# Attention: layernorm moments on ScalarE with accumulated sums, scores over four row groups at once, 71 expert tiles

**Trace summary.** One profiled execution on the slowest core, in us unless ns is written; L12 is line 12 of the kernel. 1 busy time (PEld: TensorE's weight loads), 2 busy tenths in 40 slices (PEclk: granted clock), 3 DMA queues, 4 the chain that ended last, 5 costly groups with the idle time before them and its releaser, 6 DMA issues. The chain is left out here.

```text
span 1488.1 us, 22261 instructions
## 1 busy us (share of the span) xinstructions
PE 1384.2 (93%) x7575; PEld 883.5 (59%) x7577; DVE 834.3 (56%) x1710; ACT 539.0 (36%) x1103; POOL 329.1 (22%) x357
## 2 busy tenths in 40 slices
PE   5999999988999899999999999679999999899996
PEld 2556666664565466666666666335666554477774
DVE  3999999984554122222222222257777855677774
ACT  4435555423011022222222222043444532457675
POOL 2224444410475000000000000533220000144444
PEclk9999999987999999999999999899999999999999
DMA  4545554625622011111111111312110000000001
GB/s 154 189 154 175 173 171 169 202 90 182 231 96 75 15 43 49 42 46 46 42 49 42 45 46 35 117 47 82 61 29 1 1 0 11 1 1 15 28 16 57
DMA packets 68242, 112.65 MB, mean 76 GB/s; under 512 B 8768, under 2 KB 53952, under 8 KB 64064
## 3 DMA queue, kind: packets, MB, share of 16 engines
q1 hardware_dynamic: 62016, 94.78, 19.2%
q0 software_dynamic: 6144, 16.79, 3.5%
HBM read 79.82 MB, written 31.72 MB: 75 GB/s over the span
## 5 line engine op out<-in xcount | busy, mean ns | idle before, releaser
L1582 POOL DMA_INDIRECT m_got<-outs,slot x64 | 61.2, 956 | 570.6 <-POOLq L1964 462.9
L987 DVE TENSOR_TENSOR ro_h<-ro_bB,ro_sl 128x512 f32<-128x512 f32 x72 | 49.8, 692 | 225.1 <-PE ro_bB L936 225.1
L480 DVE TENSOR_TENSOR_SCAN a_dcy<-a_gbc,a_ident 128x2048 f32<-128x2048 f32 x32 | 141.8, 4431 | 11.1 <-DMA a_gbc<-gd 7.0
L1936 POOL TENSOR_TENSOR q_hr<-q_hf,q_hr 128x512 fp32r<-128x512 f32 x64 | 83.9, 1322 | 287.7 <-ACT q_hr L1777 287.7
L931 PE MATMUL ro_bA<-Win,ro_xT 128*128 x288 | 138.2, 603 | 0.6 <-issue 0.6
L943 PE MATMUL ro_bO<-Wout,ro_hT 128*128 x576 | 136.2, 379 | 0.9 <-DVE ro_hT L980 0.9
L943 PEld LDWEIGHTS ro_bO<-Wout,ro_hT 128*128 128x128 f32 x576 | 109.4, 190 | 46.2 <-issue 35.0
L936 PE MATMUL ro_bB<-Wsw,ro_xT 128*128 x288 | 136.4, 596 | 0.0
L980 DVE COPY ro_hT<-ro_bH 128x512 f32<-128x512 f32 x72 | 49.8, 691 | 102.8 <-PE ro_bH L916 102.8
L967 ACT ACTIVATE ro_yo<-ro_bO 128x256 f32<-128x256 f32 x72 | 27.6, 384 | 207.9 <-PE ro_bO L943 207.9
L574 POOL TENSOR_TENSOR a_qk<-a_eb,a_rb 128x512 f32<-128x512 f32 x32 | 64.9, 2027 | 164.6 <-ACT a_eb L379 164.2
(11 more groups left out here) (246 smaller groups left out, 2518.3 us busy)
## 6 DMA issues: line engine op xcount, KB each, us to landing
a_gbc<-gd SPq DMA_DIRECT2D x32, 1024.0 KB, 4.8
rows<-a_zero SPq DMA_DIRECT2D x8, 1152.0 KB, 10.3
ro_xg<-rows SPq DMA_DIRECT2D x72, 128.0 KB, 2.1
outs<-ro_yo SPq DMA_DIRECT2D x72, 128.0 KB, 1.7
a_xt<-in_xTt SPq DMA_DIRECT2D x8, 512.0 KB, 3.8
X<-in_x SPq DMA_DIRECT2D x8, 512.0 KB, 5.7
Win<-in_w_in SPq DMA_DIRECT2D x8, 512.0 KB, 10.5
Wsw<-in_w_sw SPq DMA_DIRECT2D x8, 512.0 KB, 10.7
```

The costliest lines, as they stand in the source:

```text
L480: v.tensor_tensor_scan(dcy[:, :], gbc[j % 2][:, :], ident16[:, :], 0.0, ALU.mult, ALU.add).then_inc(d_done, 1)
L1582: pool.indirect_dma_start(out=got[q % 2][k][:, t, :], out_offset=None, in_=mem["outs"], in_offset=bass.IndirectOffsetOnAxis(ap=slot[:, k, ...
L1936: pool.tensor_tensor(hr[:, 1, f % 4, :], hf[f % 2][:, :], hr[:, 0, f % 4, :], ALU.subtract).then_inc(hl_done, 1)
```

**Old kernel.**

- time, median of 3 runs: 1503.24 us (1498.49 to 1511.79)
- the profiled execution's own time: 1490.12 us
- span of the profiled execution: 1488.1 us
- PE busy over the span: 1384.2 us (93%)
- DVE busy over the span: 834.3 us (56%)
- ACT busy over the span: 539.0 us (36%)
- POOL busy over the span: 329.1 us (22%)
- DVE busy from 160 to 200 us (attention): 38.84 of 40 us
- PE busy from 160 to 200 us: 38.19 of 40 us
- ACT busy from 160 to 200 us: 20.34 of 40 us
- POOL busy from 160 to 200 us: 18.39 of 40 us
- PE busy from 500 to 800 us (routed experts): 294.66 of 300 us

**Task.**

```
def _layernorm(x, axis=-1, eps=1e-05):
    m = jnp.mean(x, axis=axis, keepdims=True)
    v = jnp.var(x, axis=axis, keepdims=True)
    return (x - m) / jnp.sqrt(v + eps)
...
    def step(S, inp):
        q_t, k_t, v_t, g_t = inp
        S = g_t[:, :, None, None] * S + k_t[..., :, None] * v_t[..., None, :]
        y_t = jnp.einsum('bhi,bhij->bhj', q_t, S)
        return (S, y_t)
...
x = L0_attn_x                                   # (4, 1024, 256), 16 heads of 16
x = _layernorm(x + _L0_attn_ref(x, ...))        # the stage of the change
x = _layernorm(x + _L0_ffn_ref(x, ...))         # 8 experts, 2 for each token
x = _layernorm(x + _L1_attn_ref(x, ...))
x = _layernorm(x + _L1_ffn_ref(x, ...))
```

**Modification.** The mean and variance of the attention's norm move from VectorE to ScalarE (`moments`, with the negated mean first, then the sum of squared distances), one turn later in ScalarE's order than the tile's residual allows at the earliest: after `keep_x` and ahead of `normalize`. POOL's sequence loses the operation that negated the mean. The scores of a tile are issued as one batch over the four row groups, after both halves of `weigh`, where there were two batches, each after its half. The experts' loop runs over 71 tiles where it ran over 72, with three tiles outside the loop of four steps.

```diff
-NI = 72
-assert NI >= 2 * NTOK // P + E8 - 1 and NI % 4 == 0
+NI = 2 * NTOK // P + E8 - 1
+NROW = 72
...
                     pe.wait_ge(qm_done, 2 * (j + 1))
-                    for h in range(2):
-                        if j >= 1:
-                            pe.wait_ge(a_done, 2 * j - 1 + h)
-                        for g in range(G):
-                            for r in (2 * h, 2 * h + 1):
-                                mm = pe.matmul(bS[:, r, g * 2 * P:(g + 1) * 2 * P], qk[T % 2][32 * r:32 * r + 32, 1, g, b * P:(b + 1) * P],
-                                               qm[j % 2][32 * r:32 * r + 32, g, :, :].rearrange("p e t -> p (e t)"), start=True, stop=True)
-                        mm.then_inc(s_ready, 1)
+                    if j >= 1:
+                        pe.wait_ge(a_done, 2 * j)
+                    for g in range(G):
+                        for r in range(4):
+                            mm = pe.matmul(bS[:, r, g * 2 * P:(g + 1) * 2 * P], qk[T % 2][32 * r:32 * r + 32, 1, g, b * P:(b + 1) * P],
+                                           qm[j % 2][32 * r:32 * r + 32, g, :, :].rearrange("p e t -> p (e t)"), start=True, stop=True)
+                    mm.then_inc(s_ready, 1)
...
+                def moments(j):
+                    T, b = divmod(j, 4)
+                    act.wait_ge(res_done, j + 1)
+                    if T >= 2 and b == 0:
+                        act.wait_ge(sh_done, T - 1)
+                    if j >= 1:
+                        act.wait_ge(ag_done, j)
+                    act.activation(scrap[:, :], X[:, j, :], ACT.Copy, scale=-1.0 / D, accum_out=mv[T % 2][:, b, 0:1]).then_inc(bn_done, 1)
+                    act.wait_ge(bn_done, j + 1)
+                    act.activation(scrap[:, :], X[:, j, :], ACT.Square, bias=mv[T % 2][:, b, 0:1], accum_out=mv[T % 2][:, b, 1:2]).then_inc(ag_done, 1)
...
                     if tile(n - 6):
                         keep_x(n - 6)
+                    if tile(n - 2):
+                        moments(n - 2)
                     if tile(n - 5):
                         normalize(n - 5)
...
+                    v.wait_ge(s_ready, j + 1)
                     for h in range(2):
-                        v.wait_ge(s_ready, 2 * j + h + 1)
...
                     v.tensor_tensor(X[:, j, :], bK[:, 0:D], X[:, j, :], ALU.add).then_inc(res_done, 1)
-                    v.wait_ge(res_done, j + 1)
-                    if j >= 1:
-                        v.wait_ge(ag_done, j)
-                    v.bn_stats(stat[:, :], X[:, j, :]).then_inc(bn_done, 1)
-                    v.wait_ge(bn_done, j + 1)
-                    if T >= 2 and b == 0:
-                        v.wait_ge(sh_done, T - 1)
-                    v.bn_aggr(mv[T % 2][:, b, :], stat[:, :]).then_inc(ag_done, 1)
...
-                    link(pool.tensor_scalar(nt[:, :], mv[T % 2][:, :, 1], 1.0, EPS, ALU.mult, ALU.add))
+                    link(pool.tensor_scalar(nt[:, :], mv[T % 2][:, :, 1], 1.0 / D, EPS, ALU.mult, ALU.add))
...
-                    link(pool.tensor_scalar(nmean[:, :], mv[T % 2][:, :, 0], -1.0, 0.0, ALU.mult, ALU.add))
-                    pool.tensor_tensor(shift[T % 2][:, :], nmean[:, :], y, ALU.mult).then_inc(sh_done, 1)
+                    pool.tensor_tensor(shift[T % 2][:, :], mv[T % 2][:, :, 0], y, ALU.mult).then_inc(sh_done, 1)
...
         def run(e, body):
-            four_steps(e, 0, 4, count, count + 2, body)
+            four_steps(e, 0, 4, count // 4 * 4, count + 2, body)
```

More of the change, by code:

```diff
@@ L27 @@
 EPS = 1e-5
-NI = 72
-assert NI >= 2 * NTOK // P + E8 - 1 and NI % 4 == 0
+NI = 2 * NTOK // P + E8 - 1
+NROW = 72
+assert NROW >= NI and NROW % 8 == 0
 def wait(e, sem, value):
@@ L110, in build_attention @@
         yT = [sb(f"yT{p}", [P, G, P]) for p in range(2)]
-        stat = sb("stat", [P, 6])
+        scrap = sb("scrap", [P, D])
         mv = [sb(f"mv{p}", [P, B, 2]) for p in range(2)]
-        nmean = sb("nmean", [P, B])
         shift = [sb(f"shift{p}", [P, B]) for p in range(2)]
@@ L137, in build_attention @@
         id_done = sem("id_done")
-        FIRST, LAST, SP_OPS = -5, NT + 8, 15
+        FIRST, LAST, SP_OPS = -5, NT + 8, 14
         def tile(j):
@@ L184, in clear_rows @@
                 def clear_rows(k):
-                    r = NI * P // 8
+                    r = NROW * P // 8
                     sp.dma_start(mem["rows"][k * r:(k + 1) * r, :].rearrange("(a p) d -> p a d", p=P),
@@ L402, in masked_q @@
                     if j >= 2:
-                        act.wait_ge(s_ready, 2 * (j - 1))
+                        act.wait_ge(s_ready, j - 1)
                     for e in range(2):
@@ L883, in body @@
                         sp.dma_start(mem["outs"][bass.ds((n - 3) * P, P), :], yo[(m - 3) % 2][:, :]).then_inc(y_out[(m - 3) % 2], 16)
-                four_steps(sp, 0, 4, count, count + 3, body)
+                four_steps(sp, 0, 4, count // 4 * 4, count + 3, body)
                 if "sp" in after:
@@ L889, in _ @@
                     for p in range(2):
-                        sp.wait_ge(y_out[p], 16 * (count // 2))
+                        sp.wait_ge(y_out[p], 16 * len(range(p, count, 2)))
             @block.tensor
@@ L999, in _ @@
                 if "pool" in each:
-                    four_steps(pool, 0, 4, count, count, lambda n, m, turn: each["pool"](pool, n, m, turn))
+                    four_steps(pool, 0, 4, count // 4 * 4, count, lambda n, m, turn: each["pool"](pool, n, m, turn))
                 if "pool" in after:
@@ L1987, in build @@
             "expert": sb("expert", [1, NI], I32),
-            "rows": nc.dram_tensor("rows", (NI * P, D), F32, kind="Internal").ap(),
+            "rows": nc.dram_tensor("rows", (NROW * P, D), F32, kind="Internal").ap(),
             "outs": nc.dram_tensor("outs", (NI * P, D), F32, kind="Internal").ap(),
```

**Estimate beforehand.** The prediction took VectorE to set attention's pace and POOL's later sequence to block ScalarE. Its terms, -19 - 6 + 54 + 3, gave +32 us, taken as +28 us for slack: 1531 us, range 1500 to 1556.

**Effect.** Run time went up by 2.6%.

| | before | after |
|---|---|---|
| time, median | 1504.89 us (1498.49 to 1511.79, 4 runs) | 1546.66 us (1539.71 to 1548.98, 4 runs) |
| ratio | | 1.0264, 95% interval 1.0231 to 1.0297 |
| the profiled execution's own time / its span | 1490.12 / 1488.1 us | 1544.34 / 1542.5 us |
| attention, to the first matmul of the stage behind it | 350.71 us | 396.85 us |
| DVE busy, 160 to 200 us | 38.84 of 40 us | 31.13 of 40 us |

The kernel is 41.8 us slower. The profiled execution of before was some 15 us faster than the median of before, so the two spans differ by more (54.4 us) than the medians do. What was faster in it lies outside the stages of the change: all but attention and the experts' loop took 710.5 us, where the five other kernels' profiles show 718.9 to 724.4 us. So stages are compared by the trace, whole kernels by the ratio. The attention stage alone is 46.1 us longer.

A forecast was written before the change was run, and what follows sets the result against it.

The forecast's parts named there:

- VectorE sets the pace: Attention: VectorE is 97% busy, one scan of 4.43 us for each of 21 turns in 200 us, 9.5 to 9.8 us a turn.
- 0.61 us a turn leave it: Attention, VectorE: bn_stats and bn_aggr, 0.43 + 0.18 us a turn, go away, about 19 us over 32 tiles.
- one tile less saves 6 us: Experts' loop, PE-bound: about 22 PE instructions a tile, 1,097 in 300 us; one tile less saves about 6 us.
- ScalarE has room for two passes of about 0.6 us: Attention: ScalarE idles half of the stage, so two added passes of about 0.6 us fit.
- one score batch ends as early as two: Attention scores: one batch over four row groups should end as early as the two batches did.
- 9 us are lost in each of six groups: Attention loop: POOL's sequence ends 9 to 10 us later, blocking ScalarE's norm; 9 us in each of six groups, 54 us.
- The last link: Attention: the last phi of the group falls under another scan, and the scores wait; part of the 9 us a group.
- the forecast chain: Attention: late moments, POOL's sequence under a scan, ScalarE blocked at the norm, transposes, eviction, phi and scores late; 9 us a group.
- 3 us are lost in the tail: Tail of attention: the later order of the moments costs 3 us there, beside 54 us in the loop.
- The discount from +32 to +28 us: Whole sum: slack may absorb some of the loss, so +28 us was taken in place of +32 us.

**Why the prediction was right, and which of its terms were off.**

The main cause: the changed order takes the moments a turn later than they are ready, and POOL's sequence of small operations, which turns them into the norm's scale and shift once for each group of four tiles, had no slack. The late sequence then falls under a scan of VectorE, and ScalarE, PE and VectorE wait behind it. Moving the moments one turn earlier, with the same two passes, took the kernel from 1546.66 us to 1482.96 us; delaying only the signal that starts the sequence, in the kernel before, took it from 1506.68 us to 1561.86 us.

The forecast was slower, 1531 us in a range of 1500 to 1556, by this chain; 1546.66 us was measured. Below, a turn is the work on one tile, phi is POOL's addition that joins the two parts of the feature map, and the tail is what follows the last scan of attention. Point by point:

- That VectorE sets the pace and 0.61 us a turn leave it, 19 us in all: the direction held; the size was too large. With the moments one turn earlier attention shortened by 14.6 us, and VectorE was still busy 38.62 of 40 us (160 to 200 us). In each of the six groups of that kernel the phi that runs right behind POOL's sequence starts just ahead of the next scan, and that scan takes 4.95 us in the first and 5.22 to 5.23 us in the other five, in place of 4.43 us. That is some 4.5 us together, about what is missing; no run took it apart.
- That one tile less saves 6 us: it held. The experts' loop took 426.9 us with 72 tiles (505.71 to 932.63 us in the trace, so it starts later than the 470 us given for the page before), 421.2 us with 71 in the changed kernel (559.63 to 980.87 us) and 420.6 us in the one with the earlier moments (494.49 to 915.06 us): 5.7 and 6.4 us.
- That ScalarE has room for two passes of about 0.6 us: it held. They and the reads of their sums take 1.38 us. Added alone to the kernel before they cost nothing that could be measured (ratio 0.9978, 0.9950 to 1.0006).
- That one score batch ends as early as two: only nearly. With mean and variance back on VectorE, the batch and the 71 tiles together gave a ratio of 0.9987 (0.9964 to 1.0010), 3.4 us of the tile's 6.4 us.
- That 9 us are lost in each of six groups, 54 us: the size came out, in part by luck. From the eighth scan to the last, six groups, the changed kernel took 271.7 us (88.12 to 359.85 us) and the one with earlier moments 216.2 us (89.88 to 306.03 us): 55.6 us, 9.3 us a group. The way there was the forecast one in its first links: the moments end as a scan begins, the sequence stands still under it, ScalarE waits 7.9 us at the norm, the eviction and phi come late. The last link, that phi then falls under another scan, held in only four of six groups, where phi took 5.1 to 5.4 us; in two it slipped in ahead of the scan with 1.26 us. Of the five stretches from one of these sequences to the next, those with a held phi lasted 46.1 to 47.0 us and the others 43.7 and 43.8 us, against 36.3 to 36.5 us in the kernel with earlier moments. So groups whose phi wasn't held lost over 7 us too, and a part of the loss came by a way that the forecast didn't have, the next point.
- What the sum had no term for is the clock. After the waits PE was granted half its clock for about 10 us (144 to 154 us in one group): the scores took 2.09 us in place of 1.15 us, and from their start to the end of the turn's key transpose PE needed 12.0 us (147.76 to 159.76 us). The same turn at full clock, in the kernel with earlier moments, took 9.0 us (134.50 to 143.50 us). So some 3.0 us of the 9.3 us are slow catching up, an estimate from one group; no run took the clock apart from the waits. Without it the forecast chain would have lost some 6 us a group, by the same estimate, and not 9.
- That 3 us are lost in the tail: about twice that. From the last scan to the next stage the changed kernel took 37.0 us (359.85 to 396.85 us), the one before 30.6 us (320.10 to 350.71 us) and the one with earlier moments 30.1 us: 6.4 and 6.9 us less. In ScalarE's order the last tile's moments stand behind the eviction of a turned tile, and that eviction behind the sequence ahead, at whose norm ScalarE waited 8.3 us.

The sum by the traces: against the kernel with earlier moments the changed one lost 55.6 us in the six groups and 6.9 us in the tail, and gained 1.8 us in the first eight turns, 60.7 us in all; less the 14.6 us that the early moments save, that is the 46.1 us by which attention grew. Less 5.7 us for the tile it is 40.4 us, and the medians differ by 41.8 us. The discount from +32 to +28 us, for slack that might absorb some, was wrong: none shows.

VectorE's scan and POOL's operations hold each other up, both ways round: a four-element operation of POOL issued under a scan took 3.86 to 4.19 us, and a scan that started 0.12 us after phi took 5.43 us in place of 4.43 us. The Trainium skill, on the page "SBUF — State Buffer", section "SBUF: two separate sides", calls the port pair that VectorE and GpSimd share "an exclusive lock, not a bandwidth split", taken by whichever starts first, a GpSimd operation or, against one that reads SBUF, a VectorE operation with two SBUF inputs, as the scan is. The trace agrees with it in both orders.

**What to carry to other kernels.**

When work moves to an engine with idle time, ask not only whether it fits but when its result now arrives, and who stands in program order behind the reader of that result: here 1.4 us a turn were free, and one turn of delay cost 60.7 us of attention. Look for a consumer that runs just in time (in the kernel before, the norm followed the end of the sequence by 0.07 us) and put the producer at the first place in the order where its input is ready. An in-order engine that waits for a slow helper passes the wait on to all that it does next, for other tiles too.

**What the runs showed of the hardware.**

- A ScalarE pass with a sum of its results shows as two instructions, the pass (0.45 and 0.51 us for 256 columns) and a read of the accumulator (0.23 and 0.19 us).
- In the changed kernel PE, busy for 1.52 us of the stretch from 142 to 146 us, was granted 0.50 of its clock in the next two stretches of 4 us, the second one fully busy (4.00 of 4 us), and 0.97 in the one behind. In the kernel with mean and variance back on VectorE, 2.06 busy us of 4 were followed by 0.62. So PE's waits were followed by slow matmuls there: the 16 score matmuls of a tile took 2.09 us at half the clock in the changed kernel, and 1.15 us at full clock in the one with earlier moments.
